# Sharing and splitting VectorE's work in a one-hot embedding look-up: the first table's chunks two to a buffer, low parts in two steps

### What does this kernel compute?

```python
# 32 tables of 1000 to 125000 rows x 128, f32; ids 512 x 32
e = jnp.stack([tbl_f[ids[:, f]] for f in range(32)], axis=1)      # 512 x 32 x 128
dot = jnp.einsum('bnd,bmd->bnm', e, e)
iu, ju = jnp.triu_indices(32, k=1)
z = dot[:, iu, ju]                                                # 512 x 496
h = jnp.concatenate([z, dense_ctx], axis=1)                       # 512 x 512
h = jnp.maximum(h @ W_top1 + b_top1, 0.0)
h = jnp.maximum(h @ W_top2 + b_top2, 0.0)
y = h @ W_top3                                                    # 512 x 1
```

### Which lines change?

The first table has six chunks on VectorE, two to a buffer, so three buffers hold them; ScalarE makes its seventh and eighth chunk, the seventh first of all its work, in a buffer that the second duo's last chunk uses later. The low part of the first table comes after the sixth chunk instead of after the fourth. In the second duo (the first of two tables) its two low parts come after the third chunk instead of after the fourth, and TensorE takes the high parts of three chunks ahead instead of four, table by table; for the first table it takes five. From the third duo on every low part is made in two halves of four chunks each, with a compare between any two halves.

```diff
+FIRST_CHUNKS = 6
-LOWS = [{3: (0,)}, {3: (1, 2), 5: (3,), 6: (4,)}]
-LOWS += [{3: range(DUO_AT[j + 1], DUO_AT[j + 1] + 1), 6: range(DUO_AT[j + 1] + 1, DUO_AT[j + 2])}
-         for j in range(2, DUOS - 1)] + [{}]
-HIGHS_FIRST = [ONE_HOTS, ONE_HOTS] + [0] * (DUOS - 2)
+ALL = slice(0, HOT_CHUNKS)
+LOWER, UPPER = slice(0, HOT_CHUNKS // 2), slice(HOT_CHUNKS // 2, HOT_CHUNKS)
+LOWS = [{FIRST_CHUNKS - 1: [(0, ALL)]}, {2: [(1, ALL), (2, ALL)], 5: [(3, ALL)], 6: [(4, ALL)]}]
+for j in range(2, DUOS - 1):
+    at = {}
+    for n, i in enumerate(range(DUO_AT[j + 1], DUO_AT[j + 2])):
+        at[3 + 2 * n] = [(i, LOWER)]
+        at[4 + 2 * n] = [(i, UPPER)]
+    LOWS.append(at)
+LOWS.append({})
+HIGHS_FIRST = [5, 3] + [0] * (DUOS - 2)
...
+def chunks_before(j):
+    return FIRST_CHUNKS + (j - 1) * LAST_CHUNK if j else 0
+def buffer_of(j, c):
+    before = FIRST_CHUNKS // 2 + (j - 1) * LAST_CHUNK if j else 0
+    return before + (c // 2 if j in (0, LAST_DUO) else c)
...
-                sp.wait_ge(one_hot_ready, LAST_CHUNK * (j - 1))
+                sp.wait_ge(one_hot_ready, chunks_before(j - 1))
...
-            def split_low(i):
-                dve.wait_ge(high_ready, i + 1)
-                if i >= 4:
-                    dve.wait_ge(duo_done, duo_of(i - 4) + 1)
-                nc.vector.tensor_tensor(low[i % 4][:], whole[i % WHOLES][:], high[i % 4][:].bitcast(F32), ALU.subtract
-                                        ).then_inc(low_ready, 1)
+            def split_low(i, chunks):
+                if chunks is not UPPER:
+                    dve.wait_ge(high_ready, i + 1)
+                    if i >= 4:
+                        dve.wait_ge(duo_done, duo_of(i - 4) + 1)
+                done = nc.vector.tensor_tensor(low[i % 4][:, chunks, :], whole[i % WHOLES][:, chunks, :],
+                                               high[i % 4][:, chunks, :].bitcast(F32), ALU.subtract)
+                if chunks is not LOWER:
+                    done.then_inc(low_ready, 1)
...
-                for c in range(LAST_CHUNK):
+                for c in range(LAST_CHUNK if j else FIRST_CHUNKS):
                     compare(j, c)
...
+            def compare_seventh():
+                square_distance(0, HOT_CHUNKS + 1)
+                act.wait_ge(distance_ready, 1)
+                nc.scalar.activation(last_hot[1][:, 0, :], distance[:, 0:n_batch], ACT.Relu, bias=1.0, scale=-1.0
+                                     ).then_inc(seventh_ready, 1)
...
+            compare_seventh()
             round_high(0)
             compare_last(0)
...
                 alone = HIGHS_FIRST[j]
-                for c in range(alone):
-                    pe.wait_ge(one_hot_ready, j * LAST_CHUNK + c + 1)
-                    for t, i in enumerate(tables):
-                        if c == 0:
-                            pe.wait_ge(high_ready, i + 1)
+                for t, i in enumerate(tables):
+                    pe.wait_ge(high_ready, i + 1)
+                    for c in range(alone):
+                        wait_for_chunk(c)
                         product(high, t, c, c == 0, False)
                 for t, i in enumerate(tables):
-                    pe.wait_ge(high_ready, i + 1)
                     pe.wait_ge(low_ready, i + 1)
                     for c in range(alone):
                         used = product(low, t, c, False, False)
-                        if i == tables[-1]:
+                        if i == tables[-1] and frees_buffer(c):
                             used.then_inc(one_hot_used, 1)
```

More of the change, by code:

```diff
@@ L116, in build_tower @@
         unused = sb("unused", [P, 1])
-        numbers_sb = sb("numbers_sb", [P, HOT_CHUNKS + 1])
+        numbers_sb = sb("numbers_sb", [P, HOT_CHUNKS + 2])
         hot_id = [sb(f"hot_id{w}", [P, 2 * n_batch], I32) for w in range(2)]
@@ L185, in build_tower @@
         last_hot_ready = sem("last_hot_ready")
+        seventh_ready = sem("seventh_ready")
         duo_done = sem("duo_done")
@@ L218, in one_hot_of @@
         def one_hot_of(j, c, n):
[L220 to L223, removed]
+            buffer = one_hot[buffer_of(j, c) % ONE_HOTS]
+            if j in (0, LAST_DUO):
+                return buffer[:, c % 2, :]
+            return buffer[:].rearrange("p t s -> p (t s)")[:, 0:n]
         @block.sync
@@ L329, in compare @@
             def compare(j, c):
-                k = j * LAST_CHUNK + (c if j < LAST_DUO else c // 2)
+                k = buffer_of(j, c)
                 n = DUO_SIZES[j] * n_batch
@@ L346, in _ @@
                 dve.wait_ge(hot_id_in[j % 2], 16 * (j // 2 + 1))
-                for c in range(LAST_CHUNK):
+                for c in range(LAST_CHUNK if j else FIRST_CHUNKS):
                     compare(j, c)
-                    for i in LOWS[j].get(c, ()):
-                        split_low(i)
+                    for i, chunks in LOWS[j].get(c, ()):
+                        split_low(i, chunks)
                 if j == 1:
@@ L410, in round_high, with square_distance @@
                 nc.scalar.copy(high[i % 4][:], whole[i % WHOLES][:]).then_inc(high_ready, 1)
+            def square_distance(j, column):
+                n = DUO_SIZES[j] * n_batch
+                act.wait_ge(hot_id_in[j % 2], 16 * (j // 2 + 1))
+                nc.scalar.activation(distance[:, 0:n], hot_id[j % 2][:, 0:n], ACT.Square,
+                                     bias=numbers_sb[:, column:column + 1]).then_inc(distance_ready, 1)
+            def compare_seventh():
[3 more added lines that the diff above has]
+                                     ).then_inc(seventh_ready, 1)
             def compare_last(j):
                 n = DUO_SIZES[j] * n_batch
-                act.wait_ge(hot_id_in[j % 2], 16 * (j // 2 + 1))
-                if j >= 1:
+                if j == 0:
+                    act.wait_ge(seventh_ready, 1)
+                else:
                     act.wait_ge(last_hot_ready, j)
[L418 to L422, removed]
+                    act.wait_ge(duo_done, max(j - 1, 1))
+                square_distance(j, HOT_CHUNKS)
+                act.wait_ge(distance_ready, j + 2)
                 nc.scalar.activation(last_hot[j % 2][:].rearrange("p t s -> p (t s)")[:, 0:n], distance[:, 0:n], ACT.Relu,
@@ L556, in look_up, with wait_for_chunk, frees_buffer @@
                     pe.wait_ge(duo_placed, j - 1)
-                def product(part, t, c, first, last):
-                    hot = last_hot[j % 2] if c == LAST_CHUNK else one_hot[(j * LAST_CHUNK + c) % ONE_HOTS]
-                    return nc.tensor.matmul(sums[t], part[tables[t] % 4][:, c, :], hot[:, t, :], start=first, stop=last)
-                alone = HIGHS_FIRST[j]
-                for c in range(alone):
-                    pe.wait_ge(one_hot_ready, j * LAST_CHUNK + c + 1)
-                    for t, i in enumerate(tables):
-                        if c == 0:
-                            pe.wait_ge(high_ready, i + 1)
+                def wait_for_chunk(c):
+                    if c == LAST_CHUNK:
+                        pe.wait_ge(last_hot_ready, j + 1)
+                    elif j == 0 and c == FIRST_CHUNKS:
+                        pe.wait_ge(seventh_ready, 1)
+                    else:
+                        pe.wait_ge(one_hot_ready, chunks_before(j) + c + 1)
+                def product(part, t, c, first, last):
+                    if c == LAST_CHUNK:
+                        hot = last_hot[j % 2][:, t, :]
+                    elif j == 0:
+                        hot = one_hot_of(j, c, n_batch) if c < FIRST_CHUNKS else last_hot[1][:, 0, :]
+                    else:
+                        hot = one_hot[buffer_of(j, c) % ONE_HOTS][:, t, :]
+                    return nc.tensor.matmul(sums[t], part[tables[t] % 4][:, c, :], hot, start=first, stop=last)
+                def frees_buffer(c):
+                    return c < LAST_CHUNK if j else c % 2 and c < FIRST_CHUNKS
+                alone = HIGHS_FIRST[j]
+                for t, i in enumerate(tables):
+                    pe.wait_ge(high_ready, i + 1)
+                    for c in range(alone):
+                        wait_for_chunk(c)
                         product(high, t, c, c == 0, False)
                 for t, i in enumerate(tables):
-                    pe.wait_ge(high_ready, i + 1)
                     pe.wait_ge(low_ready, i + 1)
@@ L583, in look_up @@
                             used = product(part, t, c, c == 0 and part is high, c == LAST_CHUNK and part is low)
-                    used.then_inc(one_hot_used if c < LAST_CHUNK else duo_done, 1)
+                    if c == LAST_CHUNK:
+                        used.then_inc(duo_done, 1)
+                    elif frees_buffer(c):
+                        used.then_inc(one_hot_used, 1)
             def look_up_last(half):
@@ L594, in look_up_last @@
                     if c < LAST_CHUNK:
-                        pe.wait_ge(one_hot_ready, LAST_DUO * LAST_CHUNK + c + 1)
```

(4 more changed lines are left out.)

### What did one profiled run look like?

How to read it: one execution, slowest core, us unless ns; L and a number is a source line. 1 busy time by engine, 2 the same in 40 slices (tenths; PEclk the granted TensorE clock), 3 DMA queues, 4 the chain that set the end, 5 groups by cost and what they waited for, 6 DMA issues and landing times.

```text
span 120.3 us, 3894 instructions
## 1 busy us (share of the span) xinstructions
PE 110.7 (92%) x1612; PEld 93.5 (78%) x1612; DVE 90.7 (75%) x216; ACT 87.5 (73%) x210; POOL 77.0 (64%) x78
## 2 busy tenths in 40 slices
PE   4999898999999999999999699999999979797992
PEld 4977455778888888888888599989797849695990
DVE  3549979999999979979534999976999389729001
ACT  4088992994969979889495899568986598367322
POOL 2787878777777777777767777776777765000000
PEclk9999999999999999999999999999999999999999
DMA  2999886959869596695112222121221212000000
GB/s 60 360 402 391 297 275 194 391 192 281 345 157 397 124 353 160 213 397 141 44 44 70 50 53 61 49 64 50 60 57 49 68 49 70 1 5 0 0 5 1
DMA packets 8036, 17.98 MB, mean 149 GB/s; under 512 B 3153, under 2 KB 3921, under 8 KB 7890
## 3 DMA queue, kind: packets, MB, share of 16 engines
q1 hardware_dynamic: 5282, 12.93, 30.4%
q0 software_dynamic: 2304, 4.72, 14.4%
q10 hardware_dynamic: 432, 0.07, 0.3%
HBM read 17.45 MB, written 0.00 MB: 145 GB/s over the span
## 4 chain that ended last, share of the span: by engine, by line
PE 70%; ACT 8%; DVE 6%; POOL 6%; issue 5%; DMA 2%; POOLq 1%; DVEq 0%
PE hidden_ps L560 20%; PE gram_ps L560 16%; PE gram_ps L617 7%; PE hidden_ps L629 6%; PE hidden_ps L525 6%; POOL rows L295 5%; ACT pairs L468 5%; PE turned L543 5%; DVE one_hot L334 4%; PE turned L629 3%; DMA rows<-table_dram,row_idx 2%; DVE low L341 2%; PE hidden_ps L601 2%; PE gram_ps L601 2%; PE gram_ps L695 1%
## 5 line engine op out<-in xcount | busy, mean ns | idle before, releaser
L295 POOL DMA_INDIRECT rows<-table_dram,row_idx x72 | 76.3, 1060 | 23.5 <-issue 21.0
L334 DVE TENSOR_SCALAR one_hot<-hot_id,numbers_sb 128x1024 fp32r<-128x1024 int32 (+1 forms) x56 | 35.0, 684 | 2.8 <-DMA hot_id<-hot_ids_dram 1.5
L370 DVE COPY_PREDICATED pairs<-behind_sb,gram_ps 32x64 f32<-32x64 int32 x128 | 28.8, 225 | 9.7 <-ACT pairs L468 7.9
L468 ACT COPY pairs<-gram_ps 32x64 f32<-32x64 f32 x128 | 26.1, 204 | 6.8 <-PE gram_ps L617 5.0
L410 ACT CAST high<-whole 128x1024 fp32r<-128x1024 f32 x14 | 14.3, 1049 | 11.5 <-PE gram_ps L560 4.7
L341 DVE TENSOR_TENSOR low<-whole,high 128x1024 fp32r<-128x1024 f32 x14 | 17.0, 1217 | 2.3 <-ACT high L410 2.3
L617 PE MATMUL gram_ps<-emb_t 128*32 128x32 f32 x1024 | 13.8, 199 | 2.7 <-issue 1.1
L560 PE MATMUL hidden_ps<-one_hot,high 128*128 128x512 f32 x49 | 15.8, 402 | 0.1
L617 PEld LDWEIGHTS gram_ps<-emb_t 128*32 128x32 f32 x1024 | 11.3, 109 | 5.4 <-issue 3.3
L560 PE MATMUL hidden_ps<-one_hot,low 128*128 128x512 f32 x49 | 15.4, 393 | 0.1
L560 PE MATMUL gram_ps<-one_hot,high 128*128 128x512 f32 x42 | 13.1, 402 | 0.5 <-DVE one_hot L334 0.5
(11 more groups left out here) (66 smaller groups left out, 123.4 us busy)
## 6 DMA issues: line engine op xcount, KB each, us to landing
whole<-hot_tables_dram SPq DMA_DIRECT2D x14, 512.0 KB, 5.1
hot_id<-hot_ids_dram SPq DMA_DIRECT2D x6, 512.0 KB, 3.9
rows<-table_dram,row_idx POOLq DMA_INDIRECT x72, 3.1
w_sb<-w_dram SPq DMA_DIRECT2D x1, 1024.0 KB, 5.0
hot_id<-hot_ids_dram SPq DMA_DIRECT2D x2, 256.0 KB, 3.0
w_sb<-w_dram SPq DMA_DIRECT2D x1, 512.0 KB, 7.7
parts_sb<-spread_high SPq DMA_DIRECT2D x4, 32.0 KB
parts_sb<-spread_low SPq DMA_DIRECT2D x4, 32.0 KB
```

The lines of the kernel that those rows point to most:

```text
L295: pool.indirect_dma_start(rows[:, place * GATHERS + k, :], None, table, bass.IndirectOffsetOnAxis(row_idx[:, u * GATHERS + k:u * GATHERS + ...
L334: nc.vector.tensor_scalar(one_hot_of(j, c, n), hot_id[j % 2][:, 0:n], numbers_sb[:, c:c + 1], None, ALU.is_equal).then_inc(one_hot_ready, 1)
L370: last = nc.vector.copy_predicated(dst, mask.broadcast_to([QUAD, CHUNKS, GROUPS]), src)
L468: last = nc.scalar.copy(dst, src)
```

### How long did it take before?

| what | value |
|---|---|
| median of 3 runs | 122.3 us (122.14 to 122.43) |
| the profiled execution | 122.14 us, span 120.3 us |
| granted TensorE clock | 1.00 |
| TensorE busy | 110.7 us, 92% |
| VectorE busy | 90.7 us, 75% |
| ScalarE busy | 87.5 us, 73% |
| GpSimd busy (gather issues) | 77.0 us, 64% |
| four compares of 512 columns | 1.67 us |
| four compares of 1024 columns | 2.74 us |
| low part, 128x1024, x14 | mean 1217 ns |
| the same subtraction on 128x128 | 0.28 us |
| gather issue to rows landed, the last of block 6 | 2.52 us |
| first and last gather issue | 3.35 and 100.36 us |

### Faster or slower?

Faster: a run takes 1.7% less time than it did.

The changed kernel takes 120.38 us (median of 6 runs, 120.29 to 121.34) where the kernel before takes 122.4 (6 runs, 122.14 to 122.72): a ratio of 0.983, with a 95% interval of 0.980 to 0.986. The two profiled executions are 122.14 and 120.47 us, spans of 120.3 and 118.7, both at a granted clock of 1.00. Three of nineteen later runs of the kernel before were slow (124.5 to 125.3 us, at a granted clock of 0.986) and are left out of every comparison.

The account below looks back on a forecast made before the run. The end was bound at block 6 by TensorE and GpSimd's unbroken gather stream. The smaller of TensorE's lead (1.0 plus 0.23 us) and the stream's gain (1.8 less 0.6, 1.2) gave about 0.9 us earlier: 121.4 us, between 120.5 and 122.4.

Parts of the forecast that it names:

- TensorE's lead: First two duos: VectorE no longer waits for a buffer, so TensorE is some 1.0 us ahead through the middle.
- the gather stream's gain: GpSimd's gather issues up to block 6: held shorter by halved low parts, a net 1.2 us, uncertain by 1.
- the end moves by the smaller of TensorE's lead plus the 0.23 us it waited before, and the stream's gain: Block 6, third transpose set: already waits 0.23 us for its gather, so the lead alone brings nothing at the end.
- the third duo would begin at 19.5: Start of the kernel: table one done at about 11.0, third duo begun at about 19.5, 1.7 us earlier.
- the halves would take 0.7 us of the lead in the third and fourth duo: VectorE, third and fourth duo: halves of about 0.68 us make it 7.5 us per duo; 0.7 us taken off.
- halving saves the gather stream 1.8 us: Low parts to be halved: six meetings with gather issues cost 3.0 us; halves save perhaps 1.8 us.
- the first duos cost it 0.6: Early gather stream: some 0.6 us lost where two whole low parts now follow each other.
- the halves could meet nearly every issue: Gather stream: halves 1.37 us apart make it lose 0.6 us, block 6 waits, 122.9 us; slower given 0.12.

### Why the direction was right and the range missed

The main cause. TensorE's lead from the first two duos and the gather stream's gain from the halved low parts are worth almost nothing apart and 1.6 to 2.0 us together, because the transposes of block 6 need both TensorE and the rows of the last gather. With the new first two duos alone the kernel took 123.14 us against 122.74 before (ratio 1.0039): TensorE came 1.63 us sooner and idled 2.27 us for rows. With the halves alone it took 122.53 us (ratio 0.9972, interval 0.9938 to 1.0006): rows came 2.63 us sooner and TensorE did not. With both it takes 120.38 against 122.4 measured beside it. With the new first duos, whole low parts and two gathers left out it took 120.37.

The steps of the prediction that failed are the sizes of two terms, both too small: TensorE's lead through the middle, forecast at 1.0 us because 0.7 was taken off for the halves, and measured at 1.69; and the gather stream's gain, forecast at 1.2 us and measured at 2.15. The smaller of the two sets the end, so both had to be larger for the end to come 1.6 us earlier.

Point by point:

- That the end moves by the smaller of TensorE's lead plus the 0.23 us it waited before, and the stream's gain: held, in all five kernels that were traced. Each is set against the kernel before, by its profiled execution, in us:

| kernel | TensorE sooner at block 6, plus 0.23 | last gather of block 6 issued sooner | span shorter by |
|---|---|---|---|
| the changed kernel | 1.51 + 0.23 = 1.74 | 2.15 | 1.6 |
| new first two duos alone | 1.63 + 0.23 = 1.86 | -0.42 | -0.7 |
| halves alone | -0.48 + 0.23 = -0.25 | 2.63 | -0.3 |
| both, halves back to back | 1.92 + 0.23 = 2.15 | 1.95 | 1.7 |
| new first duos, whole low parts, two gathers left out | 2.20 + 0.23 = 2.43 | 1.79 | 1.7 |

  The span follows the smaller entry to within 0.3 us; the largest difference is in the kernel whose clock fell.
- That the third duo would begin at 19.5: it begins at 19.24, a lead of 2.0 us instead of 1.7. The first table was said to end at 11.0 and ended at 11.38, partly since the ids reached VectorE at 4.88 us instead of 4.54. The second duo, forecast at 8.5 us on TensorE, took 7.86.
- That the halves would take 0.7 us of the lead in the third and fourth duo: this term failed. The third duo lasted 7.83 us instead of 7.51 and the fourth 7.27 instead of 7.26, so 0.3 us went. VectorE was to need 7.5 us a duo, more than TensorE's 7.3, against 7.2 before; it took 7.04 and 7.02 before, and 7.23 (18.35 to 25.58) and 7.18 after, less than TensorE. A half had been taken as 0.68 us of VectorE's time in sequence. It is 0.67 to 0.69 long, but the next instruction starts 0.59 to 0.61 us after the half's start, as the timeline of the changed kernel shows:

```profile
43.27 0.69 DVE L365 TENSOR_TENSOR low<-whole,high 128x512 fp32r<-128x512 f32 x1 [0.32 <-ACT high L436]
43.88 0.75 DVE L357 TENSOR_SCALAR one_hot<-hot_id,numbers_sb 128x1024 fp32r<-128x1024 int32 x1
44.54 0.69 DVE L365 TENSOR_TENSOR low<-whole,high 128x512 fp32r<-128x512 f32 x1
```

  TensorE's lead after the duos was thus 1.69 us, not 1.0.
- That halving saves the gather stream 1.8 us and the first duos cost it 0.6: the cost was 0.66, the saving 2.81, so this term failed as well. Six stretched issues had cost 3.0 us; one of 1.38 us is left. That a shorter subtraction holds an issue shorter was right. How little is left of the hold was not foreseen: ten issues begin inside a half in the changed kernel, nine of them 0.48 to 0.62 us after its start, and those take 0.94 to 1.03 us, no longer than others. Such a meeting:

```profile
29.63 0.69 DVE L365 TENSOR_TENSOR low<-whole,high 128x512 fp32r<-128x512 f32 x1
```

```profile
30.17 0.96 POOL L318 DMA_INDIRECT rows<-table_dram,row_idx  x1 [0.31 <-issue]
```

  The tenth begins 0.13 us into its half and takes the 1.38. That nearly all met late in the half is a matter of phase and was not planned.
- The sum: a lead of 1.0 + 0.23 and a stream gain of 1.2 made 0.9 after allowance for doubt. With the lead alone put right the stream's 1.2 would still have held the end back; with both put right the sum is 1.74, and 122.3 less 1.74 is 120.6, inside the range of 120.5 to 122.4. The time, 120.38, lies 0.12 below that range. The median fell by 2.0 where the traced pair fell by 1.67. The remaining 0.3 to 0.4 is mostly the spread of the kernel before, whose profiled run lay 0.26 below its median; its other five runs took 122.30 to 122.72, and what they waited for stays open.
- That the halves could meet nearly every issue and make the stream 0.6 us later, for 122.9 us: the meetings came, the price did not. Of the 25 issues begun from 20.88 to 52.77 us 20 overlap a half, and the stream gains all the same. With the two halves back to back and no compare between them the time was 120.52 us, so the saving does not hang on the spacing of the halves either.

The mechanism of the stretched issue. Beside a subtraction of 1.21 us that began 0.54 us earlier an issue took 1.49 us. Beside two subtractions of together 1.28 us, at the same phase, it took 0.96. An issue that begins while a subtraction runs is held until that subtraction has ended: in the kernel before, the six stretched issues from the third duo on end 0.81 to 0.83 us after the end of the subtraction that they met, whether they began 0.48 or 0.54 us into it, and in the changed kernel the one of 1.38 us ends 0.82 us after its half. An issue that begins 0.13 us before a subtraction is not stretched (1.02 us at 29.93 in the kernel before). One of the six:

```profile
44.96 1.23 DVE L341 TENSOR_TENSOR low<-whole,high 128x1024 fp32r<-128x1024 f32 x1 [0.63 <-ACT high L410]
```

```profile
45.44 1.56 POOL L295 DMA_INDIRECT rows<-table_dram,row_idx  x1 [0.30 <-issue]
```

This agrees with what the Trainium skill says in SBUF — State Buffer, "Who interferes with whom": a VectorE instruction with two SBUF inputs contends with a GpSimd instruction that reads SBUF, since its second input comes through the shared read interface. That the index read of the gather is the read in question was not tried here. The same section tells of a probe in which `tensor_tensor` did not stall a DMA; for these indirect issues the measurement decides, and it shows a stretch of about 0.5 us each.

### What carries over to other kernels?

Where two streams meet at a join, cost a change by the smaller of their gains, and look for a small wait at the join (here 0.23 us): it says that one stream improved alone gives no more than that wait, and that each half of a good change, tried by itself, measures as nothing or worse. Where GpSimd issues indirect DMAs in an unbroken stream, look for issues longer than their neighbours and for the VectorE instruction that runs beside them; splitting each subtraction of 1.21 us in two took the stretched issues from six to one at a cost to VectorE of under 0.1 us for each subtraction split. Take the length of a VectorE instruction in a sequence from start to start, not from its duration.

### What did the hardware show that was not expected?

Splitting an instruction costs VectorE little: a whole low part moves the next instruction on by 1.14 us (26.27 to 27.41 in the kernel before), two halves back to back by 1.20 (24.61 to 25.81). And with the new first two duos alone TensorE waited 2.27 us for rows, and some 2 us after it had gone back to work the granted clock stood at 0.50, between 94 and 96 us. That kernel lost more than the delay of its rows: its last three transposes of block 6 were 0.41 us late (92.11 against 91.70) and its span 0.7 us longer (121.0 against 120.3). All ten of its runs show a mean granted clock of 0.985 or 0.986, while every run of the changed kernel and of the other three variants shows 0.999 or 1.000; the longest wait for rows in the traces of these is 0.69 us. That the wait brings the clock down is read from this and was not tried by itself.
